# Filling products behind the value products of an attention step

### What does this kernel compute?

```python
xn = _layernorm(x)
scores  = einsum('bqhd,bkhd->bhqk', rot(q), concat(rot(k), virtual_k)) / SCALE   # 32 heads of 32
pattern = softmax(where(mask, scores, -inf))
z       = einsum('bhqk,bkhr->bqhr', pattern, v)                                 # 64 columns a head
attn    = einsum('bqhd,hdm->bqm', z.reshape(b, s, 2048, 1), W_O)
h       = gelu(einsum('bsd,fd->bsf', xn, ternary(W1)) + b1)
ffn     = einsum('bsf,df->bsd', h, ternary(W2)) + b2
x       = x + attn + ffn
```

### What does the change do?

In the loop over steps on TensorE, the value products of the step before are issued directly behind the scores, and that step's filling products behind them. The same holds after the last step of a chunk.

```diff
                 for j in range(steps_of[c]):
                     scores(c, hp, j)
                     if last is not None:
+                        values(*last)
                         for m in fill_range(*last):
                             fill(m)
-                        values(*last)
                     last = (c, hp, j)
+            values(*last)
             for m in fill_range(*last):
                 fill(m)
-            values(*last)
```

### What did one profiled run look like?

The page is one execution under the profiler, slowest core; times in us unless marked ns, Lnnn a source line. Parts: engine busy times, 40 slices in busy tenths (PEclk is TensorE's granted clock), DMA queues, the critical chain, the costliest instruction groups (busy, mean ns, idle before and its releaser), DMA issues.

```text
span 2816.4 us, 47218 instructions; the slowest of 8 cores (2802.4 to 2816.4 us)
## 1 busy us (share of the span) xinstructions
PE 2291.8 (81%) x16756; PEld 1278.1 (45%) x16756; DVE 960.0 (34%) x1832; ACT 1149.8 (41%) x1936; POOL 421.6 (15%) x561
## 2 busy tenths in 40 slices
PE   3168988998988875299955576999999999999996
PEld 2057878887877761144321122333333333333342
DVE  5302221666200007377645554333222222212210
ACT  3132322322413300286002323774677747787610
POOL 0212221111111111000001222111111111100101
PEclk9579999999999985599976577999999999999998
DMA  9859999999898985699875258567855687755665
GB/s 247 187 109 169 167 180 164 176 167 174 164 173 147 172 214 169 189 268 311 213 165 181 90 174 268 164 162 196 234 162 161 169 242 187 181 161 159 182 198 139
DMA packets 162080, 516.60 MB, mean 183 GB/s; under 512 B 38576, under 2 KB 46896, under 8 KB 150976
## 3 DMA queue, kind: packets, MB, share of 16 engines
q0 software_dynamic: 59920, 224.11, 42.7%
q1 hardware_dynamic: 101216, 287.35, 33.6%
q10 hardware_dynamic: 720, 2.13, 0.3%
HBM read 1104.98 MB, written 97.52 MB: 427 GB/s over the span
## 4 chain that ended last, share of the span: by engine, by line
PE 58%; DMA 22%; issue 8%; DVE 5%; ACT 4%; DVEq 1%; SPq 1%; POOL 1%; ACTq 0%; POOLq 0%
DMA ring<-L_W,ov_i 11%; PE p L1494 9%; PE p L1469 8%; PE p L804 8%; PE p L815 7%; PE p L1569 7%; PE p L1447 6%; DMA wbuf<-L_W 4%; PE p L1120 3%; DMA ring<-L_W 3%; ACT expT L1587 3%; PE p L1523 3%; PE p L1138 2%; DVE expT L1610 1%; DMA xs<-xslot 1%
## 5 line engine op out<-in xcount | busy, mean ns | idle before, releaser
L1587 ACT ACTIVATE expT<-p,shcol 128x1024 bf16<-128x1024 f32 (+5 forms) x704 | 642.3, 929 | 273.4 <-PE p L1447 261.3
L1469 PE MATMUL p<-expT,v_ext 128*65 128x512 bf16 (+5 forms) x1408 | 379.9, 353 | 94.1 <-DVE expT L1610 83.8
L804 PE MATMUL p<-xTs,ring 128*128 128x128 bf16 x6144 | 379.6, 226 | 58.1 <-DMA ring<-L_W,ov_i 44.0
L815 PE MATMUL p<-ring,hT 128*128 128x256 bf16 x3072 | 366.4, 281 | 56.9 <-DMA ring<-L_W,ov_i 41.2
L804 PEld LDWEIGHTS p<-xTs,ring 128*128 128x128 bf16 x6144 | 369.8, 102 | 68.7 <-issue 64.1
L1494 PE MATMUL p<-wst 128*128 128x512 bf16 x1152 | 351.9, 386 | 6.7 <-DMA wst<-hsp 6.7
L815 PEld LDWEIGHTS p<-ring,hT 128*128 128x128 bf16 x3072 | 306.2, 101 | 110.3 <-issue 64.7
L1447 PE MATMUL p<-qrot,krot 32*128 32x512 bf16 (+5 forms) x1408 | 251.4, 354 | 15.0 <-SPq L323 11.3
L899 ACT ACTIVATE hT<-p,b1x 128x128 bf16<-128x128 f32 x512 | 146.1, 368 | 260.5 <-PE p L804 260.0
L1569 PE MATMUL p<-xch,wst 128*128 128x512 bf16 x1024 | 240.4, 388 | 7.4 <-ACT hst L1596 6.8
L1469 PEld LDWEIGHTS p<-expT,v_ext 128*65 128x65 bf16 (+1 forms) x1408 | 131.4, 114 | 247.9 <-issue 193.2
(11 more groups left out here) (223 smaller groups left out, 1923.8 us busy)
## 6 DMA issues: line engine op xcount, KB each, us to landing
ring<-L_W POOLq DMA_DIRECT2D x64, 2048.0 KB
wst<-w2t_sc SPq DMA_DIRECT2D x112, 512.0 KB, 4.2
wring<-L_W SPq DMA_DIRECT2D x64, 512.0 KB, 11.3
wst<-w1t_sc SPq DMA_DIRECT2D x64, 512.0 KB, 4.8
wst<-hsp SPq DMA_DIRECT2D x112, 256.0 KB, 4.7
wst<-wo_sc SPq DMA_DIRECT2D x56, 512.0 KB, 5.1
wbuf<-L_W SPq DMA_DIRECT2D x32, 512.0 KB, 4.6
wbuf<-L_W POOLq DMA_DIRECT2D x32, 512.0 KB, 5.2
```

What stands on the lines that cost most here:

```text
L804: ins = e.matmul(bank[n % 2][:, f * 128:f * 128 + 128], lhsT=ring[:, sl, c0:c0 + 128], rhs=xTs[:, j, a, :], start=(a == 0), stop=(a == 7))
L815: ins = e.matmul(bank[2 + n % 2][:, 0:256], lhsT=hT[:, j, f, :], rhs=ring[:, sl, f * 256:f * 256 + 256], start=(f == 0), stop=(f == 31))
L1469: ins = e.matmul(ps[0:65, k * 512 + lo:k * 512 + 512], lhsT=v_ext[0:rows, j, 2 * hp + k, :], rhs=expT[0:rows, n % 3, k, lo:512], start=(j ...
L1587: e.activation(expT[0:rows, n % 3, :, lo:512], pp[n % 2][0:rows, :].rearrange("p (k q) -> p k q", k=2)[:, :, lo:512], ACT.Exp, bias=eps_sh ...
```

### What were the times without the change?

| what | us |
|---|---|
| median of 3 runs | 2832.98 (2830.76 to 2904.35) |
| the profiled execution, its own time | 2817.99 |
| span of the profiled execution, slowest core | 2816.4 |
| TensorE (PE) busy | 2291.8 (81%) |
| ScalarE (ACT) busy | 1149.8 (41%) |
| VectorE (DVE) busy | 960.0 (34%) |
| 2120 to 2200 us (chunk 2): PE / ACT busy, granted clock | 77.69 / 61.70 of 80, 1.00 |
| 2520 to 2600 us (chunk 3): PE / ACT busy, granted clock | 78.99 / 64.47 of 80, 1.00 |

### What was predicted before the run?

The prediction took TensorE as the limit in chunks 1 to 3 of layer 1's attention and summed 2833 + 52 + 35 + 29 = 2949 us. It forecast 2948 us, 8 in 10 between 2895 and 3000.

### What happened to the run time?

Run time went up by 6.9%.

The changed kernel took 3018.54 us (median of 4 runs, 3016.68 to 3056.47) against 2834.46 us (median of 4): +184 us. The ratio is 1.0689, 95% interval 1.0601 to 1.0776.

A forecast was written before the change was run, and what follows sets the result against it.

The forecast's parts named there:

- At the start of a pair TensorE idles until the copy ends: Step 0 of head pairs, chunks 1 to 3: values wait for VectorE's copy, about 1.1 us in 47 pairs, +52 us.
- the ring scores, exponential, values, scores two steps on: Full steps: filling now stands inside, estimated 1.32 to 1.35 us a step against about 1.24; 336 steps, +35 us.
- In masked steps half a filling time: Masked steps: filling that stood in the values' mask wait now comes after it; 0.15 us, 192 steps, +29 us.
- Value products that come earlier release the copy sooner: Start of a pair: eviction released a filling product sooner, shortening the first wait only; little can be won.
- The way to end not slower: Exponential and mask ready by the values' turn: second, third terms vanish, first 0.9 us a pair, 2875 us; within 2%: 0.06.

### Why the direction was right and the size too small

The measured outcome, +184 us, has one main cause. Moved behind the value products, the filling no longer covers what those products wait for, and TensorE idles: for VectorE's copy out of their only PSUM tile at the start of a head pair (46.2 us in 44 waits on core 5, none before), for the exponential (35.2 us, before 5.2) and for the mask (66.9 us, before 21.9). A wait is longest at the start of a pair, about 1.05 us, and there the idle time also brings TensorE's granted clock down to 1.2 of 2.4 GHz, at which the fillings behind the wait then run. The starts of pairs so cost 97 us of the 188 that core 5 lost in these stretches: about 50 of waiting and 46 of clock. With the filling moved in that step alone the kernel lost 102 us, in the full steps alone 35 us, in the masked steps alone 54 us: together 191, near the 184 of the change (by the ratios 7.5% against 6.9%).

- *At the start of a pair TensorE idles until the copy ends, about 1.1 us a pair, +52 us.* The wait was right: starts of pairs at full clock went from 2.57 to 3.62 us, +1.05. The term was mis-sized, because it counted idle time alone: the prediction does not speak of the clock, and so put its cost at nothing. The clock, 1.00 before in chunks 2 and 3, fell at 30 of the 48 starts of the core read (at 2 before), and such a start took 5.49 us, 1.87 more. The starts cost +97 us on that core, not 52. This is the step of the prediction that failed: 45 of the 70 us between the forecast of 2948 us and the measured time. The two steps below add the rest, and together they carry the time past the upper bound of 3000 us.
- *That the idle time causes the fall, and the fall costs time,* was shown by putting four products that nobody reads into the wait. The value products came no sooner for it: where the clock did not fall, a start took 4.43 us with them and 4.32 without (from the scores of step 0 to those of step 2). But the time fell by 40 us where only the pair's start had been changed (+102 to +62), and by 36 us in the whole change (+184 to +148), in both cases with 95% intervals that do not meet, and with the granted clock back to 0.98 or more in chunks 2 and 3. What is left of the wait costs about 1.3 us a pair (62 us over 47 pairs).
- *In full steps the filling now stands inside the ring scores, exponential, values, scores two steps on (each score product waits for the exponential two steps back): 1.32 to 1.35 us a step, +35 us.* Right in kind and nearly in size. Alone it was 1.357 us a step, from 1.232: +42 us in these steps on core 5, +35 in the kernel's time. In the change itself, with some low clock among it, it was 1.38 us and +50 on that core. With it alone, value products waited 29.7 us for the exponential where they had waited 4.8.
- *In masked steps half a filling time, 0.15 us, over 192 steps, +29 us.* Right in kind, too small: 0.18 us a step, +42 us on that core. The sum counted four masked steps a pair, but there are five, 240 in all. The row it read also says less than it was taken to say: of the 83.8 us of waits for the mask about 62 lie in chunk 0, which has no filling. Done alone the masked steps cost +54 us, in part because they too brought the clock down, at 5 of 16 starts in the last chunk.
- *Value products that come earlier release the copy sooner:* this gave little, as was said: starts without a fall took 3.62 us in the whole change and 3.76 where only their own filling was moved. The way to end not slower, an exponential and mask ready in time, did not come about.

The Trainium skill, "TensorE: Matmul & The Clock Gate", section "A second HAM failure mode: psum-queue depth-cycling", tells of a kernel whose clock swings because TensorE idles briefly and often between groups of products. The trace agrees: pauses of about 1.2 us at the starts of pairs, and in chunks 2 and 3 a clock of 0.93 in place of 1.00. The same page, section "Terms", puts the price of time at a reduced clock at that time times one minus the clock's share. By it the 111 us more at half clock in the starts of pairs (123.9 less 13.1 on core 5) would be an estimated 55 us. The rows give less, about 46 us (30 falls of 1.87 us, less some 10 us that two falls had cost before). Part of the slow time lies in waits, where no product runs; that this is the whole difference is not shown.

### What carries over to other kernels?

Put independent work in front of the operation that waits, not behind it: moved behind in this kernel, it cost the uncovered wait (1.05 us a pair) and entered the ring that sets the next wait (+0.125 us a full step). When a change opens pauses in a TensorE that had run at full clock, price the clock too: here that added almost as much (about 46 us) as the pauses at the same place (50 us). A rise in the busy time of unchanged products (744 to 808 us) is a sign to look for in the trace, with the granted clock beside it: with the full steps alone moved it rose to 753 us although the clock stayed at 1.00 in chunks 2 and 3.

### What did the runs show of the hardware?

Short pauses can bring the clock down: in chunk 3 of the changed kernel no pause behind the chunk's first step was longer than 1.3 us, and the clock fell at 11 of 16 starts. The fall did not come at every pause. With the filling moved at all starts and nowhere else, it fell at all 16 starts of chunk 3 and at 4 of 16 in chunk 2, where the pairs are shorter; what decides which start is hit was not tried. Filling a pause with useless products can pay: 180 more matmuls made the changed kernel 1.3% faster (3018.54 to 2978.57 us; against the kernel before, +148 us instead of +184). The same number of them at a place where they had to wait for an exponential first gained nothing (3023.42 us).
